# A masked leaky-ReLU score in a graph network: one VectorE pass in place of two, with the sum in PSUM and an absolute value on ScalarE

### Which function is being tuned?

```python
e = leaky_relu(s1[:, :, None] + s2[:, None, :], negative_slope=0.2)
att = where(adj > 0, e, NEG_BIG)      # second layer: where(adj == 0, NEG_INF, e)
att = softmax(att, axis=1)            # second layer: axis=-1
h_prime = einsum('bij,bjo->bio', att, h)
```

### Which lines change?

With z the sum of row and column, leaky ReLU is 0.6 z + 0.4 |z|. The column's 0.6 share is the same for a whole row of the softmax and is left out. TensorE makes mask + 0.6 row in PSUM: for each half of a tile one bf16 product of the identity with the mask (now 0 or -9e15) and one f32 product that makes the row again. ScalarE makes 0.4 |z| from the row in SBUF with the column as bias. VectorE adds the two in one instruction, negated, with the minimum of each row. The tiles lie in psA and psD by turns in layer 0, in psC and psD in layer 1; the absolute values in `tmp` and `hcT`.

```diff
-                nc.scalar.mul(rowneg02[:, :], psC[:, :], SLOPE)
+                nc.scalar.mul(row_part[:, :], psC[:, :], ODD / EVEN).then_inc(scores_sb, 1)
-                nc.scalar.mul(colneg[:, :], psD[:, 0:T], SLOPE - 1.0).then_inc(scores_sb, 1)
+                nc.scalar.mul(col_part[:, :], psD[:, 0:T], ODD).then_inc(scores_sb, 1)
...
+            def absolute(g, layer, t):
+                if t == 0:
+                    act.wait_ge(scores_sb, 4 * g + 2 + 2 * layer)
+                if t >= 2:
+                    act.wait_ge(score_ready, 16 * g + 8 * layer + t - 1)
+                nc.scalar.activation((tmp, hcT)[t % 2][:, :], row_part[:, :], ACT.Abs,
+                                     bias=col_part[:, t:t + 1]).then_inc(abs_ready, 1)
...
                 projections(g, 0)
+                absolute(g, 0, 0)
+                absolute(g, 0, 1)
...
                 for t in range(T):
                     softmax(g, 0, t)
+                    if t + 2 < T:
+                        absolute(g, 0, t + 2)
                     if t >= 1:
                         scale_rows(g, t - 1)
...
-            def leaky(g, layer, t):
...
-                return step(V.scalar_tensor_tensor(out=psD[:, :], in0=psC[:, :], scalar=colneg[:, t:t + 1],
-                                                   in1=rowneg02[:, :], op0=ALU.add, op1=ALU.min))
...
-            def masked(g, layer, t, made):
+            def masked(g, layer, t):
                 n = 8 * layer + t
+                dve.wait_ge(abs_ready, 16 * g + n + 1)
...
-                V.tensor_tensor_reduce(out=score[:, t % 2, :], in0=psD[:, :], in1=(maskT, mask)[layer][:, t, :],
-                                       scale=1.0, scalar=3e38, op0=ALU.add, op1=ALU.min,
+                dve.wait_ge(tile_ps, 16 * g + n + 1)
+                dve.sem_inc(dve_turn, 1)
+                V.tensor_tensor_reduce(out=score[:, t % 2, :], in0=score_tiles[layer][t % 2][:, :], in1=(tmp, hcT)[t % 2][:, :],
+                                       scale=-1.0, scalar=3e38, op0=ALU.add, op1=ALU.min,
...
+            def score_tile(g, layer, t, ahead):
+                if t >= 2:
+                    pe.wait_ge(score_ready, 16 * g + 8 * layer + t - 1)
+                elif t == 1:
+                    pe.wait_ge(scores_sb, 4 * g + 2 + 2 * layer)
+                    if ahead:
+                        pe.wait_ge(wanted_ready, 3 * g + 4 + layer)
+                elif layer == 0:
+                    pe.wait_ge(proj_sb, 2 * g + 1)
+                else:
+                    pe.wait_ge(scores_sb, 4 * g + 3)
+                    pe.wait_ge(mask_ready, 3 * g + 2)
+                for h in range(2):
+                    here = score_tiles[layer][t % 2][:, COLS[h]]
+                    nc.tensor.matmul(here, ident_bf[:, :], (maskT, mask)[layer][:, t, COLS[h]], start=True, stop=False)
+                    last = nc.tensor.matmul(here, score_w[:, 2 * layer, :], hT[:, COLS[h]], start=False, stop=True)
+                last.then_inc(tile_ps, 1)
...
+                score_tile(g, 1, 0, ahead)
+                score_tile(g, 1, 1, ahead)
                 pe.wait_ge(proj_sb, 2 * g + 2)
                 for t in range(T):
+                    if t + 2 < T:
+                        score_tile(g, 1, t + 2, ahead)
                     pe.wait_ge(prob_sb, 16 * g + 8 + t + 1)
                     for h in range(2):
                         if t >= 1:
                             pe.wait_ge(probT_sb, 16 * g + 2 * t + h - 1)
                         transpose_half(psB, prob[:, t % 2, :], h).then_inc(probT_ps, 1)
                     if t >= 1:
                         attend(g, t - 1)
```

More of the change, by code:

```diff
@@ L17 @@
 SLOPE = 0.2
+EVEN = (1.0 + SLOPE) / 2
+ODD = (1.0 - SLOPE) / 2
 BIG = 9e15
@@ L97, in gnn_stack @@
         gn = sb("gn", [P, T, C], F32)
-        rowneg02 = sb("rowneg02", [P, N], F32)
-        colneg = sb("colneg", [P, T], F32)
+        row_part = sb("row_part", [P, N], F32)
+        col_part = sb("col_part", [P, T], F32)
         degree = sb("degree", [P, T], F32)
@@ L167, in gnn_stack @@
         scores_sb = sem("scores_sb")
+        tile_ps = sem("tile_ps")
+        abs_ready = sem("abs_ready")
         proj_ps = sem("proj_ps")
@@ L204, in pair_counts @@
             return psD[0:1, HALF + PAIRS * (t - 4):HALF + PAIRS * (t - 3)]
+        score_tiles = ((psA, psD), (psC, psD))
         COLS = [slice(h * HALF, (h + 1) * HALF) for h in range(N // HALF)]
@@ L488, in iteration @@
                 projections(g, 1)
+                absolute(g, 1, 0)
+                absolute(g, 1, 1)
                 if ahead >= 1:
@@ L492, in iteration @@
                     softmax(g, 1, t)
+                    if t + 2 < T:
+                        absolute(g, 1, t + 2)
                     if t >= 1:
@@ L525, in _ @@
             for a in (0, 2):
-                nc.scalar.mul(score_w[:, a, :], made[:, a, :], -1.0).then_inc(score_w_sb, 1)
+                nc.scalar.mul(score_w[:, a, :], made[:, a, :], EVEN).then_inc(score_w_sb, 1)
                 nc.scalar.copy(score_w[:, a + 1, :], made[:, a + 1, :]).then_inc(score_w_sb, 1)
@@ L638, in head @@
                 moments((1, h0[q])).then_inc(norm0_ready, 1)
-            def leaky(g, layer, t):
-                if t >= 1:
-                    dve.wait_ge(score_ready, 16 * g + 8 * layer + t)
-                return step(V.scalar_tensor_tensor(out=psD[:, :], in0=psC[:, :], scalar=colneg[:, t:t + 1],
-                                                   in1=rowneg02[:, :], op0=ALU.add, op1=ALU.min))
-            def masked(g, layer, t, made):
+            def masked(g, layer, t):
                 n = 8 * layer + t
+                dve.wait_ge(abs_ready, 16 * g + n + 1)
+                dve.sem_inc(dve_turn, 1)
                 if n >= 2:
@@ L652, in masked @@
                     dve.sem_inc(dve_turn, 1)
-                dve.wait_ge(dve_step, made)
-                V.tensor_tensor_reduce(out=score[:, t % 2, :], in0=psD[:, :], in1=(maskT, mask)[layer][:, t, :],
-                                       scale=1.0, scalar=3e38, op0=ALU.add, op1=ALU.min,
+                dve.wait_ge(tile_ps, 16 * g + n + 1)
+                dve.sem_inc(dve_turn, 1)
+                V.tensor_tensor_reduce(out=score[:, t % 2, :], in0=score_tiles[layer][t % 2][:, :], in1=(tmp, hcT)[t % 2][:, :],
+                                       scale=-1.0, scalar=3e38, op0=ALU.add, op1=ALU.min,
                                        accum_out=negmax[:, t:t + 1]).then_inc(score_ready, 1)
@@ L663, in attention @@
                 for t in range(T):
-                    made = leaky(g, layer, t)
+                    masked(g, layer, t)
                     if ahead:
                         select_pass(g + 1, t_ahead, t + 1)
-                    masked(g, layer, t, made)
                     if layer == 0 and 1 <= t < T - 1:
@@ L719, in iteration @@
                 restart_links()
-                V.tensor_scalar(flat(mask[:, :, :]), flat(kinds[q][:, :, :]), 0.0, BIG, ALU.is_le, ALU.mult).then_inc(mask_ready, 1)
+                V.tensor_scalar(flat(mask[:, :, :]), flat(kinds[q][:, :, :]), 0.0, -BIG, ALU.is_le, ALU.mult).then_inc(mask_ready, 1)
                 if ahead == 0:
@@ L735, in iteration @@
                     select(g + 1, (3, 4), range(5, PASSES))
-                dve.wait_ge(maskT_sb, 8 * g + T)
-                dve.wait_ge(scores_sb, 2 * g + 1)
                 attention(g, 0, ahead >= 1, 5)
-                V.tensor_scalar(flat(mask[:, :, :]), flat(kinds[q][:, :, :]), 0.0, BIG, ALU.is_equal, ALU.mult).then_inc(mask_ready, 1)
+                V.tensor_scalar(flat(mask[:, :, :]), flat(kinds[q][:, :, :]), 0.0, -BIG, ALU.is_equal, ALU.mult).then_inc(mask_ready, 1)
                 invert_sum(g, T - 2)
@@ L760, in iteration @@
                     reduce(g + 1, 3)
-                dve.wait_ge(mask_ready, 3 * g + 2)
-                dve.wait_ge(scores_sb, 2 * g + 2)
                 attention(g, 1, ahead >= 1, 7)
@@ L965, in iteration @@
                     sum_pairs(g + 1, 0)
+                score_tile(g, 0, 0, ahead)
+                score_tile(g, 0, 1, ahead)
                 for t in range(T):
+                    if t + 2 < T:
+                        score_tile(g, 0, t + 2, ahead)
                     pe.wait_ge(prob_sb, 16 * g + t + 1)
```

### What does the profiler show before the change?

The page is one execution under the profiler, slowest core; times in us unless marked ns, Lnnn a source line. Parts: engine busy times, 40 slices in busy tenths (PEclk is TensorE's granted clock), DMA queues, the critical chain, the costliest instruction groups (busy, mean ns, idle before and its releaser), DMA issues.

```text
span 2033.7 us, 18336 instructions
## 1 busy us (share of the span) xinstructions
PE 994.6 (49%) x5254; PEld 655.6 (32%) x5254; DVE 1628.3 (80%) x2542; ACT 680.2 (33%) x1184; POOL 1419.8 (70%) x1438
## 2 busy tenths in 40 slices
PE   0000063556535654475545555276555665376676
PEld 0000041433324332352324332163325342363363
DVE  8636787879879889898888888899888889874663
ACT  2001032343333433343333333252433433242443
POOL 5777777777777777777777777777777777774000
PEclk9999967687677778587677787687677768586878
DMA  4223321234221332233321342224321332122000
GB/s 150 84 62 97 110 83 50 67 93 123 74 60 55 109 121 61 61 94 104 95 60 57 97 126 70 61 70 129 103 61 55 101 112 70 52 59 61 1 1 11
DMA packets 93007, 158.09 MB, mean 78 GB/s; under 512 B 25364, under 2 KB 59416, under 8 KB 92888
## 3 DMA queue, kind: packets, MB, share of 16 engines
q0 software_dynamic: 47936, 104.95, 17.6%
q1 hardware_dynamic: 44952, 51.79, 7.7%
HBM read 147.33 MB, written 9.31 MB: 77 GB/s over the span
## 4 chain that ended last, share of the span: by engine, by line
POOL 58%; issue 24%; DVE 9%; PE 6%; ACT 2%; DMA 1%; POOLq 1%; DVEq 0%; ACTq 0%
POOL gath L323 57%; DVE top L608 2%; DVE agg L633 2%; DVE key L610 2%; PE psA L893 2%; DMA gath<-blank 1%; PE psB L971 1%; PE psB L862 1%; PE psA L935 1%; POOL gath L352 1%; DVE hcT L701 0%; POOLq L344 0%; ACT maskT L399 0%; DVE key L596 0%; PE psC L873 0%
## 5 line engine op out<-in xcount | busy, mean ns | idle before, releaser
L323 POOL DMA_INDIRECT gath<-h_rows,idx x1392 | 1397.3, 1004 | 440.5 <-issue 422.9
L633 DVE TENSOR_REDUCE agg<-gath 128x128 f32<-128x3200 f32 x64 | 356.3, 5572 | 199.5 <-DMA gath<-h_rows,idx 122.3
L608 DVE MAX8 top<-key 128x8 f16<-128x1024 f16 x256 | 307.7, 1218 | 6.1 <-DVE key L596 2.0
L383 ACT ACTIVATE prob<-score,negmax 128x1024 f32<-128x1024 f32 x128 | 147.0, 1149 | 345.1 <-DVE negmax L654 218.1
L610 DVE MATCH_REPLACE8 key<-top,key 128x1024 f16<-128x1024 f16 x192 | 231.4, 1208 | 0.0
L971 PE MATMUL psB<-prob,gz 128*128 128x512 f32 x256 | 144.8, 699 | 164.5 <-ACT gz L393 164.5
L862 PE MATMUL psB<-ident,hn 128*128 128x128 f32 x192 | 52.9, 433 | 267.6 <-ACT hn L423 250.3
L644 DVE SCALAR_TENSOR_TENSOR psD<-psC,colneg,rowneg 128x1024 f32<-128x1024 f32 x128 | 165.1, 1290 | 15.9 <-ACT colneg L371 13.6
L893 PE MATMUL psA<-mask,score 128*128 128x512 bf16 x768 | 169.6, 380 | 4.0 <-ACT score L455 4.0
L862 PE MATMUL psB<-ident,prob 128*128 128x128 f32 x512 | 81.4, 311 | 157.5 <-ACT prob L383 125.8
L423 ACT ACTIVATE hn<-xs,shift,root 128x128 f32<-128x128 f32 x168 | 66.9, 481 | 235.3 <-DVE shift L583 235.3
(11 more groups left out here) (121 smaller groups left out, 1623.0 us busy)
## 6 DMA issues: line engine op xcount, KB each, us to landing
raw<-in_adj_dram SPq DMA_DIRECT2D x64, 512.0 KB, 4.2
gath<-h_rows,idx POOLq DMA_INDIRECT x1392
h<-in_x_dram SPq DMA_DIRECT2D x8, 512.0 KB, 5.0
h_rows<-h SPq DMA_DIRECT2D x8, 512.0 KB, 3.9
xs<-in_x_dram SPq DMA_DIRECT2D x8, 512.0 KB, 3.8
gath<-blank POOLq DMA_DIRECT2D x8, 512.0 KB
out_dram<-xs SPq DMA_DIRECT2D x8, 512.0 KB
gath<-blank POOLq DMA_DIRECT2D x6, 640.0 KB
```

The lines of the kernel that those rows point to most:

```text
L323: nc.gpsimd.indirect_dma_start(out=gath[:, t % GSLOTS, s * C:(s + 1) * C], out_offset=None, in_=h0_rows[q][:, :], in_offset=bass.IndirectO ...
L383: nc.scalar.activation(prob[:, t % 2, :], score[:, t % 2, :], ACT.Exp, bias=negmax[:, t:t + 1], scale=-1.0, accum_out=total[:, t:t + 1]).t ...
L608: last_pass[t] = step(V.max(top[:, t, eight], keys))
L633: V.tensor_reduce(out=agg[:, t, :], in_=gath[:, slot, :].rearrange("p (s c) -> p c s", c=C), axis=AX_X, op=ALU.max).then_inc(reduced, 1)
```

### What were the times without the change?

| | before |
|---|---|
| profiled execution, time / span | 2035.49 us / 2033.7 us |
| VectorE busy | 1628.3 us (80%) |
| GpSimd busy | 1419.8 us (70%) |
| TensorE matmul busy | 994.6 us (49%) |
| ScalarE busy | 680.2 us (33%) |
| granted TensorE clock, mean | 0.776 |
| chain that ended last | GpSimd 58%, issue 24%, VectorE 9%, TensorE 6%, ScalarE 2% |
| L644, leaky, 128 instructions | 165.1 us, 1290 ns each |
| L654, mask and minimum, 2 x 64 instructions | 77.5 us for each layer, 1211 ns each |
| last gather of GpSimd starts at | 1859.7 us |

### Faster or slower?

Change in run time: +0.88%.

The changed kernel took 2054.1 us (median of 4 runs, 2051.06 to 2056.05) against 2035.88 us: ratio 1.0088, 95% interval 1.0071 to 1.0106, so 14 to 22 us slower. The profiled execution of it took 2055.1 us with a span of 2053.3 us, 19.6 us longer than the span before.

A forecast was written before the change was run, and what follows sets the result against it. GpSimd was taken to set the pace until its last gather at 1859.7 us, then ScalarE's loop in layer 0 and nearly full TensorE in layer 1: 2035.8 + 7 + 13 = 2056 us, range 2044 to 2078.

The forecast's parts named there:

- the two mechanisms: Last graph: the absolute value lengthens ScalarE's chain in layer 0, plus 7 us; score tiles load a nearly full TensorE in layer 1, plus 13 us.
- GpSimd sets the pace up to the last gather: Until 1859.7 us GpSimd's gathers set the time, so 165 us of passes taken from VectorE gain nothing there.
- The longer attention loops of the first seven graphs: Before the last graph, the lengthened loops were expected to fit into waits VectorE already spends on gathers, costing nothing.
- Layer 0 of the last graph: About four absolute values of 1.02 us in ScalarE's loop, 4 us, and a late first score tile, about 3 us: plus 7 us.
- late first tile: Layer 0, last graph: the first score tile waits for projections to leave psA and is made on TensorE, about 3 us.
- Layer 1, its second attention: Last graph: TensorE nearly full, 2.3 us a score tile, 18 us for eight, some 5 us in gaps: plus 13 us.
- the 5 us said to fall into gaps at the start: Layer 1, last graph: some 5 of the score tiles' 18 us were expected to fit into gaps at the start.
- The other side: VectorE holds the last graph's layer 1, tiles run in TensorE's gaps: end near 2026 us; chance of any faster result 0.07.
- A slow TensorE clock in the middle loops: Worse outcome than forecast: the clock is slow in the middle loops, so they no longer fit into the waits; no separate chance given.

### Why was the prediction right?

The main cause: GpSimd set the pace up to its last gather, so nearly all of VectorE's saved passes were off the path that sets the end; what replaced them, a pass on ScalarE and a score tile on TensorE, was on it in the last of eight graphs. Of the 128 saved passes four stood on the chain before, two at the start of each of that graph's attention layers (1.30 us each). With that one graph's scores made in the old way the kernel took 1.0009 of the time before (1.0000 to 1.0019), with all eight in the new way 1.0088. Forecast were 2056 us in a range of 2044 to 2078; 2054.1 us were measured. The direction, the place and the two mechanisms were right; that the sum came within 2 us is partly luck, as its terms were off by more and on both sides.

- **GpSimd sets the pace up to the last gather, so 165 us less of VectorE work are worth nothing there.** Right. VectorE was busy 153.5 us less and the last graph began 2.2 us later. GpSimd waited 1.2 us for VectorE's reductions, before as after. The page "Perfetto Trace Analysis" of the Trainium skill (section "Identifying the Most-Contended Engine") advises to optimise the engine with the highest occupancy first, and its section "Optimization Strategy" adds that this engine can change over time. By occupancy alone that was VectorE at 80%; the trace doesn't bear the first rule out here, since GpSimd at 70%, with 0.30 us between gathers, held the time.
- **The longer attention loops of the first seven graphs fit into VectorE's waits for gathers.** Right: those waits fell from 200 to 160 us and GpSimd was not held up.
- **Layer 0 of the last graph, its first attention: plus 7 us, from the absolute value in ScalarE's chain (4 us) and a late first tile (3 us).** Right in mechanism, 7.8 us measured, with two terms that the sum lacked. The gap before each of four products grew by 1.04 us, 4.2 us together, as forecast. The first product came 4.5 us later, counted from ScalarE's copy of the mask with which the layer begins; 2.3 us of this went when six of eight absolute values were left out in the last graph, so only some 2.2 us are left for the late tile with the first two absolute values. Behind the fifth product the last two came another 1.0 us later; ScalarE waited 0.74 us for VectorE's reciprocals. Against this the clock gave 1.8 us back: the first product had a granted clock of 0.50 before, after TensorE had stood idle for 5.30 us, and took 3.75 us; after, with score tiles ahead of it, it had 1.00 and took 1.96. Without those six absolute values the layer lost 5.9 of the 7.8 us.
- **Layer 1, its second attention: plus 13 us, as TensorE is nearly full and gets 2.3 us a tile.** Right in mechanism, too large by 3 us: 9.8 us measured. A tile took 2.15 us, and eight make 17.2. The mis-sized term is the 5 us said to fall into gaps at the start; it was 7.4. TensorE's gaps there were 2.41 and 1.96 us, 4.4 together. Most of the rest is the clock: the transposes of the second tile and the first product took 1.94 and 3.14 us on the chain before, at a granted clock of 0.55 (1957.3 to 1962.5 us), and 0.87 and 1.79 us after, at 1.00, which gives back 2.4 us. So the first product came only 2.5 us later for the four tiles made ahead of it; in the loop behind it one interval between products grew by 0.80 us and three by 2.15, 7.25 us together. With six of eight tiles left out in the last graph layer 1 took 39.5 us in place of 47.5. That VectorE's saved passes were off this chain held for the loop, not for its start, where two of them stood on it.
- **The other side, in which VectorE's two instructions held the last graph's layer 1 and TensorE had room.** It did not come: TensorE had no room, and with six of eight tiles left out the distance of two products went from 4.81 back to 2.65 us.
- **A slow TensorE clock in the middle loops, named as a worse outcome.** It did not come: the mean granted clock rose from 0.776 to 0.832, and from 288 to 1867 us, in seven windows of some 228 us each, from 0.73 to 0.75 before to 0.78 to 0.82 after.

The misses of the two layers, 0.8 us too little and 3.2 too much, nearly cancel with a third term that the sum lacked: 2.2 us before the last graph. GpSimd's gathers were busy 1399.4 us in the kernel after against 1397.3 before, and the last one began at 1861.5 us against 1859.7. That the change makes this term isn't shown: each figure is from one profiled execution, and in three further kernels, whose first seven graphs are made alike, the last gather began at 1864.4, 1865.6 and 1866.5 us. With only the last graph in the old way about 2 us of loss remained (0 to 4), which leaves it open too.

### What carries over to other kernels?

Before work is moved off the busiest engine, ask which engine sets the time in each stretch: here GpSimd's gathers, one graph ahead, hid everything up to 1860 us of 2034, and only the stretch with nothing left to hide behind counted. In such a stretch price the work where it lands: a pass of 1.04 us put in program order between two steps of a chain costs 1.04 us a turn, however idle its engine looks, and 2.15 us on an engine that is full costs 2.15. A transformation can also be applied to some iterations only, or not at all where the pipeline drains.

### What was not expected?

Taking work away from TensorE made the kernel no faster: ratio 1.0081 in place of 1.0088. With six of eight score tiles left out of the last graph, layer 0 took 73.2 us against 67.7 with them: its loop kept the same 2.81 us between two products, now with TensorE idle, the granted clock there fell from 1.00 to 0.50 and a product from 1.96 to 3.75 us. In the kernel before, the same loop, behind its first product, had gaps of only 1.77 us and a granted clock of 1.00:

```profile
1909.00:1928.00 19.00, 10.01 (x21) 3.66 (x22) 12.51 (x18) 8.05 (x16) 0.00 (x0) 1.00 0.00 0
```

The page "TensorE: Matmul & The Clock Gate" of the Trainium skill says in its section "What's actually happening" that "the default state is throttled, and activity releases the throttle"; the trace agrees, with 1.00 where the tiles fill the gaps of 2.81 us and 0.50 where they don't. So the tiles that cost layer 1 its time kept the clock up in layer 0, and an experiment that removes work from TensorE has to be read by stretch, with the granted clock beside it, and not by its total.
